# A gated mLSTM and spiking-FFN kernel: upper bf16 halves read in place from fp32 words, all squares on ScalarE, steps in a new order

**Profile.** How to read it: one execution, slowest core, us unless ns; L and a number is a source line. 1 busy time by engine, 2 the same in 40 slices (tenths; PEclk the granted TensorE clock), 3 DMA queues, 4 the chain that set the end, 5 groups by cost and what they waited for, 6 DMA issues and landing times. The chain is left out here.

```text
span 736.9 us, 17412 instructions
## 1 busy us (share of the span) xinstructions
PE 631.4 (86%) x6064; PEld 528.3 (72%) x6064; DVE 597.5 (81%) x1314; ACT 466.7 (63%) x1020; POOL 396.5 (54%) x427
## 2 busy tenths in 40 slices
PE   0254686889999989998999989998999999999985
PEld 0144675768787778877888778877887887787875
DVE  4577668889799979998799979997999889878543
ACT  4366665578577847676667747684778756764431
POOL 5346636656584656576466657575556645642000
PEclk9998789989999999999999999999999999999998
DMA  6946513396155724564266606672455444100000
GB/s 209 156 104 138 124 45 84 88 166 142 30 133 110 138 61 102 117 132 102 73 104 136 154 19 132 124 146 63 103 117 89 88 74 86 63 1 29 30 30 28
DMA packets 73174, 71.31 MB, mean 97 GB/s; under 512 B 8704, under 2 KB 68736, under 8 KB 73088
## 3 DMA queue, kind: packets, MB, share of 16 engines
q1 hardware_dynamic: 71968, 70.02, 44.8%
q10 hardware_dynamic: 1120, 0.18, 0.1%
HBM read 27.44 MB, written 8.39 MB: 49 GB/s over the span
## 5 line engine op out<-in xcount | busy, mean ns | idle before, releaser
L727 POOL TENSOR_TENSOR c_lo<-decay,c_hi 128x512 bf16<-128x512 f32 x128 | 156.6, 1229 | 103.4 <-ACT c_hi L720 103.4
L1029 PE MATMUL y_ps<-wpr,relu 128*128 128x256 f32 x680 | 167.5, 388 | 0.1
L1029 PEld LDWEIGHTS y_ps<-wpr,relu 128*128 128x128 f32 x680 | 125.9, 192 | 16.6 <-ACT relu L1015 0.6
L993 PE MATMUL z_ps<-x_hi,wfc_hi 128*128 128x512 f32 (+1 forms) x288 | 125.3, 435 | 5.4 <-ACT relu L1003 3.0
L703 ACT ACTIVATE decay<-arg_ps,lqk_col 128x512 f32<-128x512 f32 x128 | 87.3, 682 | 36.2 <-PE arg_ps L680 25.7
L993 PE MATMUL z_ps<-x_hi,wfc_lo 128*128 128x512 f32 (+1 forms) x288 | 107.3, 373 | 0.0
L993 PE MATMUL z_ps<-x_lo,wfc_hi 128*128 128x512 f32 (+1 forms) x288 | 106.9, 371 | 0.0
L711 DVE TENSOR_TENSOR decay<-qk_ps,decay 128x512 f32<-128x512 f32 x128 | 86.7, 677 | 17.9 <-PE qk_ps L692 11.8
L720 ACT ACTIVATE c_hi<-decay 128x512 bf16<-128x512 f32 x128 | 79.1, 625 | 22.6 <-DVE decay L711 22.5
L1003 ACT ACTIVATE relu<-z_ps 128x512 f32<-128x512 f32 (+1 forms) x96 | 52.3, 544 | 60.1 <-PE z_ps L993 59.5
L1029 PE MATMUL y_ps<-wpr,w_raw 128*128 128x256 f32 x344 | 84.2, 386 | 0.1
(11 more groups left out here) (136 smaller groups left out, 1632.8 us busy)
## 6 DMA issues: line engine op xcount, KB each, us to landing
v_in<-ctx_rows SPq DMA_DIRECT2D x32, 256.0 KB, 3.9
kT_in<-ctx_cols SPq DMA_DIRECT2D x32, 256.0 KB, 2.9
x_in<-x SPq DMA_DIRECT2D x32, 256.0 KB, 3.0
k_stack<-kT_hi SPq DMA_DIRECT2D x64, 128.0 KB, 3.3
k_stack<-kT_lo SPq DMA_DIRECT2D x64, 128.0 KB, 3.9
q_stack<-qT_hi SPq DMA_DIRECT2D x64, 128.0 KB, 4.3
q_stack<-qT_lo SPq DMA_DIRECT2D x64, 128.0 KB, 4.8
out<-w_raw SPq DMA_DIRECT2D x32, 256.0 KB, 3.4
```

Of the source, the lines that this page charges most:

```text
L727: e.tensor_tensor(c_lo[i % NCH][:, :], decay[i % NUN][:, :], c_hi[i % NCH][:, :], ALU.subtract).then_inc(sem("c_lo"), 1)
L993: ins = e.matmul(z_ps[:, tokens(q)], lhsT, rhs, start=(n == 0), stop=(n == len(terms) - 1))
L1029: ins = e.matmul(y_ps[:, t, :], relu[n % NRE][:, t * P:(t + 1) * P], wpr[:, j, :], start=(j == 0 and t % ST == 0), stop=(j == FT - 1), ski ...
```

**Timings so far.**

| | before |
|---|---|
| median of 3 runs | 738.58 us (737.99 to 739.53) |
| profiled execution | 738.68 us, span 736.9 us |
| mean granted TensorE clock | 0.97 |
| busy: PE / PEld / DVE | 631.4 / 528.3 / 597.5 us |
| busy: ACT / POOL | 466.7 / 396.5 us |

**Reference program.**

```python
# B=32 sequences, S=256 tokens, D=256; NH=8 heads of DH=32; F=1024
def mlstm(q, k, v):                       # q = layernorm(x), k = v = ctx
    ifg = concat([q, k, v], -1)
    ig = (ifg @ igate_w.T + igate_b).T;  fg = (ifg @ fgate_w.T + fgate_b).T
    cs = cumsum(log_sigmoid(fg), axis=1)
    log_D = where(tril, cs[:, :, None] - cs[:, None, :], -inf) + ig[:, None, :]
    max_log_D = max(log_D, axis=-1, keepdims=True)
    C = (einsum('hsd,htd->hst', qh, kh) / sqrt(DH)) * exp(log_D - max_log_D)
    normalizer = maximum(abs(C.sum(-1, keepdims=True)), exp(-max_log_D))
    h = einsum('hst,htd->hsd', C / (normalizer + EPS), vh)
    return (h - h.mean(-1)) / sqrt(h.var(-1) + LN_EPS) * ln_scale   # per token over D

def ffn(x):                               # threshold neuron, 5 steps
    y = square(relu(x @ W_fc.T)) @ W_proj.T
    # five steps of mem = 0.9 mem + y - reset; the share of steps with mem > 1

x = x + tanh(g_xattn) * mlstm(layernorm(x), ctx, ctx)
x = x + tanh(g_ffn) * ffn(layernorm(x))
```

**Modification.**

`top(tile)` reads an fp32 tile as bf16 and takes every second element, which is the upper half of each word. It takes the place of the bf16 copies `c_hi`, `kw_hi` and `s_hi`: TensorE reads it as stationary operand (`decay`, `kw`) or moving operand (`state_f`), GpSimd reads it to form the low parts, and the three copying steps on ScalarE are gone. The upper half is the truncated value where the copy was a rounded one. `decay` has six buffers in place of three and is held until `pv` has read it. The squares of chunks 3 and 7 move from GpSimd to ScalarE. The lists of steps of all five engines are in a new order, in the opening part and in the repeated part; of these lists only the beginnings of three (the DMA queue's, ScalarE's and TensorE's) are shown.

```diff
@@ -5,7 +5,7 @@
 from concourse import mybir
 
 
-SQUARES_ON_POOL = (3, 7)
+SQUARES_ON_POOL = ()
 
...
@@ -69,7 +69,7 @@
     NG = len(GROUPS)
 
 
-    NX, NC, NQ, NK, NST, NV, NAM, NUN, NCH, NX1, NX2, NRE, NXL = 8, 2, 6, 4, 3, 2, 2, 3, 5, 3, 2, 6, 2
+    NX, NC, NQ, NK, NST, NV, NAM, NUN, NCH, NX1, NX2, NRE, NXL = 8, 2, 6, 4, 3, 2, 2, 6, 5, 3, 2, 6, 2
 
     with ExitStack() as ctx:
         def sb(name, shape, dt):
...
 
 
         decay = [sb(f"decay{i}", [P, BANK], fp32) for i in range(NUN)]
-        c_hi = [sb(f"c_hi{i}", [P, BANK], bf16) for i in range(NCH)]
         c_lo = [sb(f"c_lo{i}", [P, BANK], bf16) for i in range(NCH)]
 
 
         kw = sb("kw", [P, D], fp32)
-        kw_hi = sb("kw_hi", [P, D], bf16)
         kw_lo = sb("kw_lo", [P, D], bf16)
         state_f = sb("state_f", [P, NH * VW], fp32)
-        s_hi = sb("s_hi", [P, NH * VW], bf16)
         s_lo = sb("s_lo", [P, NH * VW], bf16)
         denom = sb("denom", [P, ST, NH], fp32)
         rdenom = sb("rdenom", [P, ST, NH], fp32)
...
@@ -195,12 +192,16 @@
 
         SLOTS = range(1, B // 4 + 3)
 
+        def top(tile):
+
+            return tile.bitcast(bf16)[:, 1::2]
+
         def misc_order():
 
-            order = [("q", 0), ("g", 0), ("q", 1), ("g", 1), ("gT", 0), ("gT", 1), ("fT", 0), ("q", 2),
-                     ("g", 2), ("q", 3), ("g", 3), ("fT", 1), ("gT", 2), ("q", 4), ("g", 4), ("q", 5),
-                     ("x2", 0), ("fT", 2), ("g", 5), ("q", 6), ("q", 7), ("g", 6), ("x2", 1), ("g", 7),
-                     ("gT", 3), ("fT", 3), ("q", 8), ("g", 8)]
+            order = [("q", 0), ("g", 0), ("q", 1), ("g", 1), ("gT", 0), ("q", 2), ("fT", 0), ("gT", 1),
+                     ("g", 2), ("q", 3), ("fT", 1), ("g", 3), ("q", 4), ("gT", 2), ("q", 5), ("g", 4),
+                     ("fT", 2), ("q", 6), ("g", 5), ("g", 6), ("q", 7), ("x2", 0), ("g", 7), ("x2", 1),
+                     ("gT", 3), ("q", 8), ("fT", 3), ("g", 8)]
             for n in SLOTS:
                 order += [("q", 4 * n + 5), ("g", 4 * n + 5), ("x2", 4 * n - 2), ("x2", 4 * n - 1),
                           ("q", 4 * n + 6), ("g", 4 * n + 6), ("q", 4 * n + 7), ("g", 4 * n + 7), ("gT", n + 3),
...
@@ -699,7 +700,7 @@
             i = b * U + u
             e.wait_ge(sem("arg"), i + 1)
             if i - NUN >= 0:
-                e.wait_ge(sem("c_lo"), i - NUN + 1)
+                e.wait_ge(sem("pv"), (i - NUN) // UPH + 1)
             e.activation(decay[i % NUN][:, :], arg_ps[:, :], ACT.Exp, bias=lqk_col[:, :]).then_inc(sem("decay"), 1)
 
         def cmul(e, b, u):
@@ -710,21 +711,15 @@
             e.wait_ge(sem("decay"), i + 1)
             e.tensor_tensor(decay[i % NUN][:, :], qk_ps[:, :], decay[i % NUN][:, :], ALU.mult).then_inc(sem("cmul"), 1)
 
-        def c_hi_step(e, b, u):
+        def c_lo_step(e, b, u):
             if not 0 <= b < B:
                 return
             i = b * U + u
             e.wait_ge(sem("cmul"), i + 1)
             if i - NCH >= 0:
                 e.wait_ge(sem("pv"), (i - NCH) // UPH + 1)
-            e.activation(c_hi[i % NCH][:, :], decay[i % NUN][:, :], ACT.Copy).then_inc(sem("c_hi"), 1)
-
-        def c_lo_step(e, b, u):
-            if not 0 <= b < B:
-                return
-            i = b * U + u
-            e.wait_ge(sem("c_hi"), i + 1)
-            e.tensor_tensor(c_lo[i % NCH][:, :], decay[i % NUN][:, :], c_hi[i % NCH][:, :], ALU.subtract).then_inc(sem("c_lo"), 1)
+            c = decay[i % NUN][:, :]
+            e.tensor_tensor(c_lo[i % NCH][:, :], c, top(c), ALU.subtract).then_inc(sem("c_lo"), 1)
 
         def pv(e, b, half):
             if not 0 <= b < B:
@@ -737,10 +732,10 @@
                 e.wait_ge(sem("state_own"), b + 1)
             for u in range(first, first + UPH):
                 kt, heads = UNITS[u]
-                slot = (b * U + u) % NCH
+                i = b * U + u
                 for h, cols in unit_spans(kt, heads):
                     out_cols = pv_ps[:, kt, h * VW:(h + 1) * VW]
-                    hi, lo = c_hi[slot][:, cols], c_lo[slot][:, cols]
+                    hi, lo = top(decay[i % NUN][:, cols]), c_lo[i % NCH][:, cols]
                     vh, vl = v_hi[b % NV][:, kt, h, :], v_lo[b % NV][:, kt, h, :]
                     e.matmul(out_cols, hi, vh, start=True, stop=False, skip_group_check=True)
                     e.matmul(pv_ps[:, kt, h * VW:h * VW + DH], hi, vl, start=False, stop=False, skip_group_check=True)
@@ -763,24 +758,16 @@
             e.wait_ge(sem(f"ld_v{b % NC}"), 16 * (b // NC + 1))
             e.wait_ge(sem("fT_free"), g + 1)
             if b - 1 >= 0:
-                e.wait_ge(sem("k_weigh_lo"), b)
+                e.wait_ge(sem("state"), b)
             e.tensor_tensor(kw[:, :].rearrange("p (c d g) -> p c g d", c=DC, g=HPC),
                             v_in[b % NC][:, 0, :].rearrange("p (c g d) -> p c g d", c=DC, g=HPC),
                             spread(floor[g % 3][:, ST, row:row + NH], DH), ALU.mult).then_inc(sem("k_weigh"), 1)
 
-        def k_weigh_hi(e, b):
+        def k_weigh_lo(e, b):
             if not 0 <= b < B:
                 return
             e.wait_ge(sem("k_weigh"), b + 1)
-            if b - 1 >= 0:
-                e.wait_ge(sem("state"), b)
-            e.activation(kw_hi[:, :], kw[:, :], ACT.Copy).then_inc(sem("k_weigh_hi"), 1)
-
-        def k_weigh_lo(e, b):
-            if not 0 <= b < B:
-                return
-            e.wait_ge(sem("k_weigh_hi"), b + 1)
-            e.tensor_tensor(kw_lo[:, :], kw[:, :], kw_hi[:, :], ALU.subtract).then_inc(sem("k_weigh_lo"), 1)
+            e.tensor_tensor(kw_lo[:, :], kw[:, :], top(kw[:, :]), ALU.subtract).then_inc(sem("k_weigh_lo"), 1)
 
         def state(e, b):
             if not 0 <= b < B:
@@ -790,7 +777,7 @@
             if b - 1 >= 0:
                 e.wait_ge(sem("h_norm"), b)
             for c in range(DC):
-                hi, lo = kw_hi[:, c * P:(c + 1) * P], kw_lo[:, c * P:(c + 1) * P]
+                hi, lo = top(kw[:, c * P:(c + 1) * P]), kw_lo[:, c * P:(c + 1) * P]
                 vh = v_hi[b % NV][:, 0, c * HPC:(c + 1) * HPC, :].rearrange("p h e -> p (h e)")
                 vl = v_lo[b % NV][:, 0, c * HPC:(c + 1) * HPC, :]
                 most = inter_ps[:, c, :].rearrange("p (g e) -> p g e", e=VW)[:, :, 0:DH]
@@ -809,19 +796,13 @@
             e.tensor_tensor(by_head(state_f[:, :]), inter_ps.rearrange("p c (g e) -> p c g e", g=HPC), mine,
                             ALU.mult).then_inc(sem("state_own"), 1)
 
-        def state_hi(e, b):
+        def state_lo(e, b):
             if not 0 <= b < B:
                 return
             e.wait_ge(sem("state_own"), b + 1)
             if b - 1 >= 0:
                 e.wait_ge(sem("inter"), b)
-            e.activation(s_hi[:, :], state_f[:, :], ACT.Copy).then_inc(sem("state_hi"), 1)
-
-        def state_lo(e, b):
-            if not 0 <= b < B:
-                return
-            e.wait_ge(sem("state_hi"), b + 1)
-            e.tensor_tensor(s_lo[:, :], state_f[:, :], s_hi[:, :], ALU.subtract).then_inc(sem("state_lo"), 1)
+            e.tensor_tensor(s_lo[:, :], state_f[:, :], top(state_f[:, :]), ALU.subtract).then_inc(sem("state_lo"), 1)
 
         def inter(e, b):
 
@@ -831,8 +812,9 @@
             n = b % NQ
             for c in range(DC):
                 cols = slice(c * HPC * VW, (c + 1) * HPC * VW)
-                for i, (q, part) in enumerate(((qT_hi, s_hi), (qT_hi, s_lo), (qT_lo, s_hi))):
-                    ins = e.matmul(inter_ps[:, c, :], q[n][:, c, P:S], part[:, cols], start=(i == 0), stop=(i == 2),
+                s_top = top(state_f[:, cols])
+                for i, (q, part) in enumerate(((qT_hi, s_top), (qT_hi, s_lo[:, cols]), (qT_lo, s_top))):
+                    ins = e.matmul(inter_ps[:, c, :], q[n][:, c, P:S], part, start=(i == 0), stop=(i == 2),
                                    skip_group_check=True)
             ins.then_inc(sem("inter"), 1)
 
...
@@ -1068,79 +1050,100 @@
 
 
         def sync_program(e):
-            load_values(e, 0)
             load_k(e, 0)
             load_x(e, 0)
             load_x(e, 1)
             load_x(e, 2)
+            setup_load_wfc(e)
             load_k(e, 1)
-            setup_load_wfc(e)
+            load_values(e, 0)
+            load_x(e, 3)
             load_k(e, 2)
-            load_k(e, 3)
-            load_x(e, 3)
-            load_values(e, 1)
-            stack_heads(e, 0)
             load_x(e, 4)
             load_x(e, 5)
+            stack_heads(e, 0)
+            load_x(e, 6)
+            load_k(e, 3)
             stack_heads(e, 1)
...
@@ -1154,376 +1157,358 @@
             q_hi(e, 1)
             gates_out(e, 1)
             gate_softplus(e, 0)
+            ln1_rstd(e, 1)
+            ln1_apply(e, 2)
+            q_hi(e, 2)
             am_split(e, 0, 0)
-            ln1_rstd(e, 1)
+            floor_exp(e, 0)
             am_split(e, 0, 2)
+            ln1_apply(e, 3)
             gate_softplus(e, 1)
-            floor_exp(e, 0)
```

(364 more changed lines are left out.)

558 lines of the change are left out of this document (190 added, 368 removed).

**Outcome.** The kernel now needs 4.0% less time.

| | before | changed |
|---|---|---|
| median | 738.62 us (737.99 to 739.53, 4 runs) | 709.15 us (707.35 to 711.67, 4 runs) |
| ratio, 95% interval | | 0.9603 (0.957 to 0.9635) |
| span of the profiled execution | 736.9 us | 705.5 us |
| busy: PE / DVE | 631.4 / 597.5 us | 621.5 / 576.3 us |
| busy: ACT / POOL | 466.7 / 396.5 us | 402.5 / 338.7 us |

The account below looks back on a forecast made before the run. TensorE was taken to bound the steady part, busy 379.64 of 400 us. Sum: 738.6 less 4 (steady part), 5 (opening) and 1 (clock) = 728.6 us; predicted 729 us, range 716 to 742.

Parts of the forecast that it names:

- the wait for the score multiplication stays: Steady part, 200 to 600 us: TensorE's longest wait, 12.3 us for the score multiplication on VectorE, was to remain.
- the shorter chains and the new order give back 4 us in the steady part: Steady part, 200 to 600 us: of TensorE's 20.4 us idle time, 4 us were to come back.
- The opening was put at 6 us: First 200 us: shorter way to first value products and earlier loads give 5 us, a clock that falls less 1 us.
- The microsecond for the clock: Opening: the granted clock, down to 0.68 from 60 to 80 us, was to fall less, giving 1 us.
- At the end nothing changes: End of the kernel: no gain or loss was expected there.
- the copies lie beside the bound: ScalarE loses three copies, the largest 79.1 us in all; nearly all of this was held to lie beside TensorE's bound.
- the change removes no VectorE work: Whole kernel: the change was said to remove no matrix product and no VectorE work.
- The squares: ScalarE takes 36 squares more from GpSimd, at 575 ns each 21 us; held to lie nearly all beside the bound.
- The strongest way to slower: Value products: if loads picking every second bf16 took 191 ns like fp32, 1,024 loads cost 97 us more, 836 us.
- The premise that the value products are paced by loads of 96 ns: Value products on TensorE: loads of 128 columns of weights, 96 ns each, were said to set their pace.

**Why the prediction was wrong, step by step.**

The prediction said 729 us (716 to 742); the changed kernel took 709.15 us, and 738.62 before. The direction was right, the size was not: 29.5 us in place of 10.

**The main cause.** TensorE bounds the kernel and was idle for 31.5 us in the six middle rounds of the repeated lists (480.0 us); in the changed kernel it is idle for 11.5 us (453.4 us). Most of what went is the wait of the next score product for VectorE's multiplication, 12.3 us in the 400 us from 200 to 600 us before and 0.9 us after. VectorE's multiplications took as long as before (677 and 681 ns each); they were late because a long step, the output step that writes `w_raw`, stood ahead of them in VectorE's list, for 9.3 of the 12.3 us. With everything changed but the order of the lists the kernel took 728.74 us. With two moves in VectorE's list on top, which put score multiplications ahead of statistics and of the output step, it took 717.83 us. So 19.6 of the 29.5 us hang on the new order, and more than half of these come from two places in VectorE's list. The place and what GpSimd does at that time are not separated: the output steps behind which TensorE waited took 2.90 us beside GpSimd's work and take 1.28 us alone, so by these numbers some 1.6 of the 2.09 us of such a wait (an estimate) are the price of the meeting. The moves ended both, and the large output steps went from 1921 to 1433 ns on average. It was not the squares' meeting alone: with all squares off GpSimd and nothing moved, the same waits were still 1.67 us. What the other changes of place give one by one is open. The remaining 10 to 11 us came with the copies gone: with only the upper halves read in place (and a second buffer of `kw`), in the old order, the kernel took 728.39 us.

**The step that failed: that the wait for the score multiplication stays, and that the shorter chains and the new order give back 4 us in the steady part.** It took the wait for a property of VectorE's work, which the change leaves alone. It is a property of two in-order lists that meet through one bank. At 425.65 us TensorE had issued a score product; its multiplication was free to run at 426.0 us, but stood behind an output step of 2.90 us, and TensorE stood still for 2.09 us. The six rounds gave 26.6 us in 480, some 22 in 400, where 4 was put down: 20.0 us of idle time and 6.6 us of busy time. The latter was no term of the prediction at all. The granted clock, at its upper level of 2.4 GHz for most of the rounds, is a part of it: in two rounds of the kernel before its mean was 0.98, and TensorE was busy for 76.8 and 76.7 us in them, against 75.6 and 75.2 us in the rounds ahead of each at 1.00. The four middle rounds of the changed kernel, all at 1.00, have 74.8 to 75.1 us. What made the rest of the busy time shorter is open. The main gain is not the clock's: middle rounds at 1.00 took 80.0 and 79.6 us before and take 75.7 to 76.8 us now.

**The opening was put at 6 us and gave 0.9.** The first score multiplication of sequence 4 came at 122.9 us before and at 122.0 us after. TensorE idled for 59.8 us before it and 60.0 us after the change, and the granted clock of that stretch was lower, 0.87 against 0.92. Earlier loads and a shorter chain did not help there: TensorE's first long wait, for the normalized x from ScalarE, went from 15.7 to 16.8 us (the last number of each line, first before, then changed).

```profile
PE misc_ps L445 <- ACT xln L397: 17.6, 2, 15.7
```

```profile
PE misc_ps L446 <- ACT xln L398: 20.3, 2, 16.8
```

The microsecond for the clock found no support either. One execution of the changed kernel had a mean granted clock of 0.996 over the whole span and took 709.82 us; the other three had 0.966 to 0.974 and took 707.35 to 711.67 us.

**"At the end nothing changes": 3.9 us went** (134.0 to 130.1 us). With the halves in place alone the end already took 131.2 us, so most of this seems to come with the copies gone.

**That the copies lie beside the bound was only half right.** Removing them in the old order gave about 11 us, although from 200 to 600 us TensorE had no wait for ScalarE or GpSimd by name. The execution profiled there was the slowest of its four, 6.8 us below the one before, and TensorE's idle time accounts for 6.6 of them (105.5 to 98.9 us): 2.8 us in the opening, 1.8 in the six rounds, 2.0 at the end. Which chain was shortened stays open. That the change removes no VectorE work was true of the steps and not of their time: with the copies gone VectorE was busy for 582.1 us in place of 597.5. One step alone, the update of `x`, which reads two tiles in SBUF, fell by 16.8 us (before, then with the halves alone in the old order):

```profile
L898 DVE SCALAR_TENSOR_TENSOR x<-h_rows,rstd,x_in 128x256 f32<-128x256 f32 x64 | 57.0, 930 | 1.1
```

```profile
L882 DVE SCALAR_TENSOR_TENSOR x<-h_rows,rstd,x_in 128x256 f32<-128x256 f32 x64 | 40.2, 668 | 1.1
```

Its shortest took 471 ns in the kernel before and its longest 1391, so it has time to lose to what goes on beside it. Neither which GpSimd steps it met less nor that the 11 us come from there is shown; in the changed kernel the step takes 821 ns on average again. In the new order the copies matter far more: with the three copies put back, two buffers of `decay` fewer and one of `c_lo`, it took 751.43 us, and with the score copies made but never read 721.77 us. The lists of the new order place ScalarE's steps in time that the copies used to take, so the parts of the change do not add up: order and squares without the halves are no gain, halves alone give 11 us, all give 29.5 us.

**The squares** were no term of the sum and hardly are one: 728.39 us and 728.74 us without and with them on ScalarE in the old order; 714.48 and 709.15 us in the new one, with intervals that overlap.

**The strongest way to slower did not come.** Loads of every second bf16 would have cost 97 us if they took as long as fp32 loads (191 ns). They took 98 ns, the packed ones 96. The Trainium skill says this in "TensorE: Matmul & The Clock Gate", section "Weight-path perf modes — Fast Weight Load (FWL) and DoubleRow": the fast load is on for 128 weights that are not fp32, and its columns may be "packed or strided". The trace agrees. The premise that the value products are paced by loads of 96 ns was wrong as well: they start about 26 ns apart, in both kernels.

```profile
375.22 0.18 PE L740 MATMUL pv_ps<-v_hi,decay 128*128 128x33 bf16 x1
375.25 0.18 PE L741 MATMUL pv_ps<-v_lo,decay 128*128 128x32 bf16 x1
375.27 0.18 PE L742 MATMUL pv_ps<-v_hi,c_lo 128*128 128x33 bf16 x1
375.30 0.18 PE L740 MATMUL pv_ps<-v_hi,decay 128*128 128x33 bf16 x1
```

**What to carry to other kernels.**

When a bounding engine waits for another engine that is not full, look at what stands ahead of the awaited step in that engine's list before calling the wait fixed: here two moved lines gave 10.9 us of 728.7. Count the idle time of the bounding engine per round of the steady loop and treat all of it as within reach of a new order; in this kernel 5.2 us of an 80.0 us round fell to 1.9 us. Freed time on an engine beside the bound was worth 11 us here in the old lists and more in lists laid out anew, and the new order was worth nothing with the copies back in the time that it relies on. A step that VectorE does with two operands in SBUF has no fixed price: where GpSimd's work falls beside it decides, so count it at its place in the timeline.

**What the runs showed of the hardware.**

VectorE's output step, which reads two tiles from SBUF, takes 1.28 us alone and up to 2.90 us beside GpSimd; the score multiplication, which reads one operand from PSUM, takes 0.68 us either way (656 to 693 ns in all 128 of the kernel before). In the kernel before GpSimd was hit too: a square that began at 428.48 us beside the output step took 2.01 us, where the median is 1.04. The 14 large output steps, before and changed:

```profile
L1057 DVE SCALAR_TENSOR_TENSOR w_raw<-spikes,rate_g,x 128x1024 f32<-128x1024 bf16 x14 | 27.0, 1925 | 0.0
```

```profile
L1039 DVE SCALAR_TENSOR_TENSOR w_raw<-spikes,rate_g,x 128x1024 f32<-128x1024 bf16 x14 | 19.6, 1398 | 0.0
```

The Trainium skill, "SBUF — State Buffer", section "SBUF: two separate sides", has VectorE operations with two SBUF inputs and GpSimd operations that read SBUF exclude each other for a whole instruction. By that rule the 2.90 us are 1.28 us of work and an estimated 1.6 us of waiting. GpSimd's two operations ahead of the square took 1.15 and 0.68 us in that time, 0.2 us more than the waiting, so the trace agrees roughly.

Reading the upper half of fp32 words as bf16 cost TensorE nothing that these traces show, as stationary operand (98 against 96 ns) or as moving one (`state_f` products 228 to 230 ns, 234 with the packed copy), and GpSimd's low part of a score took 1081 ns on average from the halves and 1229 ns from the copy (medians 1041 and 1163).
